# Delta rule attention in a transformer block: value side of each pair moved three passes back, scan split five to two

**Trace summary.** One profiled execution on the slowest core, in us unless ns is written; L12 is line 12 of the kernel. 1 busy time (PEld: TensorE's weight loads), 2 busy tenths in 40 slices (PEclk: granted clock), 3 DMA queues, 4 the chain that ended last, 5 costly groups with the idle time before them and its releaser, 6 DMA issues. The chain is left out here.

```text
span 2137.4 us, 39723 instructions; the slowest of 8 cores (2113.8 to 2137.4 us)
## 1 busy us (share of the span) xinstructions
PE 1767.6 (83%) x12352; PEld 997.1 (47%) x12352; DVE 1115.4 (52%) x2419; ACT 809.3 (38%) x1661; POOL 613.7 (29%) x1325
## 2 busy tenths in 40 slices
PE   8999969888657766869998999999989998846874
PEld 3444424443323333435555555555555555535552
DVE  0554366677556662435655565555555554523136
ACT  1111126765646663324344443434344433412011
POOL 1101101111034441045433454533344533340000
PEclk9999979998888997889999999999999999955987
DMA  8000015100000001011111111111101111122700
GB/s 224 20 20 1 0 47 170 40 31 31 16 9 1 1 1 53 5 40 45 40 43 46 25 33 46 41 43 44 39 19 46 44 41 24 26 89 63 219 0 10
DMA packets 140637, 92.75 MB, mean 43 GB/s; under 512 B 109968, under 2 KB 119312, under 8 KB 137104
## 3 DMA queue, kind: packets, MB, share of 16 engines
q1 hardware_dynamic: 138704, 80.50, 14.4%
q10 hardware_dynamic: 1728, 9.71, 1.5%
HBM read 80.75 MB, written 8.91 MB: 42 GB/s over the span
## 5 line engine op out<-in xcount | busy, mean ns | idle before, releaser
L1388 PE MATMUL bank<-da_x_t,da_weights 128*128 128x512 f32 x1024 | 520.2, 634 | 28.0 <-DVE da_conv_q L1983 23.1
L1915 DVE SCALAR_TENSOR_TENSOR da_conv<-bank,da_taps,da_conv 128x511 f32<-128x511 f32 (+2 forms) x384 | 286.8, 747 | 131.8 <-ACT da_conv L1655 104.8
L1388 PEld LDWEIGHTS bank<-da_x_t,da_weights 128*128 128x128 f32 x1024 | 181.2, 196 | 181.6 <-issue 172.2
L1839 POOL TENSOR_TENSOR da_outer_product<-da_blocks_inv,da_blocks_in 128x126 f32<-128x126 f32 (+22 forms) x496 | 174.0, 351 | 194.2 <-DMA da_blocks_in<-da_grams 125.4
L1843 POOL TENSOR_TENSOR da_blocks_inv<-da_blocks_inv,da_outer_product 128x126 f32<-128x126 f32 (+22 forms) x496 | 183.5, 370 | 75.1 <-POOL da_outer_product L1839 6.1
L1812 POOL TENSOR_TENSOR da_roots<-da_eps_sums,columns 128x8 f32<-128x8 f32 x32 | 52.4, 1639 | 331.3 <-DVE da_eps_sums L1938 331.3
L1655 ACT ACTIVATE da_conv<-bank,da_taps 128x512 f32<-128x512 f32 x128 | 87.9, 686 | 95.1 <-PE bank L1388 95.1
L542 ACT ACTIVATE xa_probs<-bank,xa_neg_max 128x512 f32<-128x512 f32 x128 | 87.0, 684 | 79.3 <-DVE xa_neg_max L626 76.5
L626 DVE TENSOR_REDUCE xa_neg_max<-bank 128x1 f32<-128x512 f32 x128 | 82.3, 685 | 64.8 <-PE bank L463 64.7
L2002 DVE SCALAR_TENSOR_TENSOR da_state<-da_state,da_decay_end,bank 128x128 f32<-128x128 f32 x192 | 57.3, 339 | 95.4 <-PE bank L1495 95.4
L473 PE MATMUL bank<-squares,xa_probs 128*128 128x128 f32 x512 | 75.7, 293 | 34.2 <-DVE xa_probs_t L638 30.7
(11 more groups left out here) (346 smaller groups left out, 3320.2 us busy)
## 6 DMA issues: line engine op xcount, KB each, us to landing
da_weights<-qkvz_dram SPq DMA_DIRECT2D x16, 1024.0 KB, 6.1
da_blocks_in<-da_grams SPq DMA_DIRECT2D x32, 256.0 KB, 4.0
raw<-gate_t_dram ACTq DMA_DIRECT2D x4, 1408.0 KB, 14.8
x_tok<-x_dram SPq DMA_DIRECT2D x1, 4096.0 KB, 26.5
xa_ctx_tok<-ctx_dram SPq DMA_DIRECT2D x16, 256.0 KB, 2.9
xa_ctx_t<-ctx_tiles_dram SPq DMA_DIRECT2D x16, 256.0 KB, 2.7
da_grams<-x_tok SPq DMA_DIRECT2D x128, 32.0 KB, 1.7
da_inverses<-da_blocks_inv SPq DMA_DIRECT2D x32, 128.0 KB, 3.0
```

The lines of the kernel that those rows point to most:

```text
L1388: mm = pe.matmul(project_bank[s][:, :], weights[h % 2][:, c, K + n, :], x_t[:, c, b, :], start=c == 0, stop=c == KT - 1)
L1839: pool.tensor_tensor(product, blocks_inv[:, below, j:j + 1].to_broadcast(shape), blocks_in[:, j:j + 1, 0:j].to_broadcast(shape), ALU.mult) \
L1915: dve.scalar_tensor_tensor(conv[s][:, k:SEQ], project_bank[s][:, 0:SEQ - k], taps[:, h, (K + n) * TAPS + 3 - k:(K + n) * TAPS + 4 - k], co ...
```

**Timings so far.**

| what | before |
|---|---|
| time, median of 3 runs | 2141.93 us (2138.63 to 2148.98) |
| profiled execution, its own time | 2138.94 us |
| its span, slowest core (1) | 2137.4 us |
| spans of the eight cores | 2113.8 to 2137.4 us |
| TensorE busy | 1767.6 us (83%) |
| VectorE busy | 1115.4 us (52%) |
| ScalarE busy | 809.3 us (38%) |
| GpSimd busy | 613.7 us (29%) |
| first and last projection product of the delta stage (core 1) | 838.8 us, 1856.1 us |

**Computes.**

```python
mixed = silu(causal_conv(hidden @ W_qkv, conv_w))   # 4 taps, depthwise
q, k, v = split(mixed); q = l2norm(q) * DK ** -0.5; k = l2norm(k)
beta = sigmoid(hidden @ W_b)
g = -exp(A_log) * softplus(hidden @ W_a + dt_bias)
for t in range(512):                                # state S: 128 x 128
    S = S * exp(g[t])
    delta = (v[t] - k[t] @ S) * beta[t]
    S = S + outer(k[t], delta)
    o[t] = q[t] @ S
o = rms_norm(o * silu(hidden @ W_z)) * norm_weight
y = o @ W_out
```

**Modification.** The value projection, its convolution and SiLU, the turning of keys and values, and the gate product move from `a` to `n`, three passes behind the key projection; values are turned at the start of the next pass (`r`). The weights come in two transfers (query and key, value and gate). The scan takes chunks 0 to 4 forward and 6 and 5 backward. Token buffers shrink from 5 to 2 and value buffers from 4 to 2. The first passes hold other set-up steps. The order on ScalarE and VectorE is rewritten to match. TensorE's loop, and the core of the rest:

```diff
-    LAST = Q8 - 1
-    Q, K, V, Z = range(4)
+    LAST, AHEAD = Q8 - 1, 5
+    Q, K = V, Z = range(2)
...
-    KEYS, TOKENS, VALUES, GRAMS, SCALES, HEADS = 5, 5, 4, 4, 8, 3
+    KEYS, TOKENS, VALUES, GRAMS, SCALES, HEADS = 5, 2, 2, 4, 8, 3
...
+                def bank_free(it, s):
+                    pe.wait_ge(*dve_keys.now(min(it - 1, PAIRS - 1), f"tap3_{s}"))
+                    pe.wait_ge(*dve_values.now(it - 1 - SOLVED, f"tap3_{s}"))
+                    if s == 0:
+                        pe.wait_ge(*dve_query.now(min((it - 1) // 2, H - 1), "tap3"))
+                        pe.wait_ge(*act_gate.now((it - 1 - SOLVED) // 2, "z"))
...
                 def products_forward(i):
                     pe.wait_ge(*act_blocks.now(i, "new"))
                     pe.wait_ge(*dve_gram.now(min(i + SOLVED, PAIRS - 1), "n_t"))
-                    for c in range(4):
+                    pe.wait_ge(*act_turn_k.now(i, "k1"))
+                    for c in range(AHEAD):
...
                 def outputs(i):
-                    pe.wait_ge(*dve_scan.now(i, "reach4"))
+                    pe.wait_ge(*dve_scan.now(i, f"state{AHEAD - 1}"))
+                    pe.wait_ge(*act_turn_v.now(i, "v1"))
```

VectorE's pass:

```diff
                 for it in range(PAIRS + SOLVED + 1):
                     a, n, r = it, it - SOLVED, it - SOLVED - 1
                     if has(r):
                         carry(r, 0)
                         reaches(r, LAST)
+                    if 0 < a < PAIRS:
+                        taps_k(a, 0)
+                    if it % 2 == 1 and has(a):
+                        query_norms(a // 2)
+                    if has(r):
                         remain(r, 1)
                         back(r, 6)
-                    if has(a):
-                        conv_taps(a, 0, 0, "k")
-                    if it % 2 == 0 and has(a - 1):
-                        query_norms(a // 2 - 1)
-                    if has(n):
-                        turned_inverse(n)
-                    if has(r):
                         carry(r, 1)
                         reaches(r, 6)
                     if has(a):
-                        conv_taps(a, 1, 0, "k")
+                        taps_k(a, 1)
                     if has(r):
                         remain(r, 2)
                         back(r, 5)
                     if has(n):
                         own_keys(n)
-                    if has(a):
-                        conv_taps(a, 0, 1, "v")
                     if has(r):
                         carry(r, 2)
                         reaches(r, 5)
+                    if has(n):
+                        turned_inverse(n)
                     if has(a):
                         gram_sums(a)
+                        scaled_gram(a)
                     if has(r):
                         remain(r, 3)
-                        back(r, 4)
+                    if has(n):
+                        taps_v(n, 0)
+                    if has(n):
+                        taps_v(n, 1)
+                    if has(r):
+                        carry(r, 3)
                     if has(n):
                         own_weights(n)
-                    if has(a):
-                        scaled_gram(a)
                     if has(r):
-                        carry(r, 3)
-                        reaches(r, 4)
-                    if has(a):
-                        conv_taps(a, 1, 1, "v")
+                        remain(r, 4)
                     if has(a) and a % 2 == 0:
                         taps_q(a // 2)
+                    if has(r):
+                        carry(r, 4)
                     if has(r):
                         output(r)
```

More of the change, by code:

```diff
@@ L1152, in delta_attention @@
             t_, a_t = sb("t", [P, Q8, Z0]), sb("a_t", [P, Q8, Z0])
-            forward, backward = sb("forward", [P, 4, P]), sb("backward", [P, S, 3, OWN])
+            forward, backward = sb("forward", [P, AHEAD, P]), sb("backward", [P, S, LAST - AHEAD, OWN])
             p_own, y_own = sb("p_own", [P, OWN]), sb("y_own", [P, OWN])
@@ L1188, in delta_attention @@
             own_in = sem("own_in")
[L1190 to L1197, removed]
+            pe_keys, pe_values = Steps(sem("pe_keys"), each("k_", S)), Steps(sem("pe_values"), each("v_", S))
+            act_keys, act_values = (Steps(sem(f"act_{n}"), [f"{m}_{s}" for s in range(S) for m in ("tap", "silu")]) for n in ("keys", "values"))
+            dve_keys, dve_values = (Steps(sem(f"dve_{n}"), [f"tap{k}_{s}" for s in range(S) for k in (1, 2, 3)]) for n in ("keys", "values"))
+            pe_gram = Steps(sem("pe_gram"), ["gram"])
+            pe_turn_k, pe_turn_v = Steps(sem("pe_turn_k"), ["k0", "k1"]), Steps(sem("pe_turn_v"), ["v0", "v1"])
+            act_turn_k, act_turn_v = Steps(sem("act_turn_k"), ["k0", "k1"]), Steps(sem("act_turn_v"), ["v0", "v1"])
             dve_gram = Steps(sem("dve_gram"), ["masked", "sums", "eps", "inv", "scales", "n_t"])
@@ L1310, in _ @@
                 for h in range(2):
-                    weights_of(h)
+                    key_weights_of(h)
+                for h in range(2):
+                    value_weights_of(h)
                 for it in range(PAIRS + 2):
                     if it % 2 == 0 and 2 <= it // 2 + 1 < H:
-                        weights_of(it // 2 + 1)
+                        key_weights_of(it // 2 + 1)
+                    if it % 2 == 1 and 2 <= it // 2 < H:
+                        value_weights_of(it // 2)
                     if it % 2 == 1 and has(it - 3):
@@ L1379, in project, with project_k @@
+                def project_k(i, s, steps):
                     h, b = at(i, s)
                     for c in steps:
[L1381 to L1387, removed]
@@ new lines, in project_v @@
+                def project_v(i, s, steps):
+                    h, b = at(i, s)
+                    for c in steps:
+                        if c == 0:
+                            pe.wait_ge(value_weights_in[h % 2], 16 * (h // 2 + 1))
+                            if has(i + SOLVED):
+                                pe.wait_ge(*dve_keys.now(i + SOLVED, f"tap3_{s}"))
+                            else:
+                                bank_free(i + SOLVED, s)
+                        mm = pe.matmul(project_bank[s][:, :], value_weights[h % 2][:, V, c, :], x_t[:, c, b, :],
+                                       start=c == 0, stop=c == KT - 1)
+                        if c == KT - 1:
+                            mm.then_inc(*pe_values.step(f"v_{s}"))
@@ L1400, in gram @@
                             mm = pe.matmul(gram_bank[rows(s), chunk(c)], keys(i, s, c), keys(i, s, c), start=True, stop=True)
-                    mm.then_inc(*pe_turn.step("gram"))
+                    mm.then_inc(*pe_gram.step("gram"))
                 def turn_k(i, half):
-                    pe.wait_ge(*(act_turn.now(i, "k0") if half else act_turn.now(i - 1, "v1")))
+                    pe.wait_ge(*(act_turn_k.now(i, "k0") if half else act_turn_v.now(i - 1, "v1")))
                     for c in range(4):
                         mm = pe.transpose(turn_bank[:, c * P:(c + 1) * P], k_feat[i % KEYS][:, 4 * half + c, :, :].rearrange("p s n -> p (s n)"), ident)
-                    mm.then_inc(*pe_turn.step(f"k{half}"))
+                    mm.then_inc(*pe_turn_k.step(f"k{half}"))
                 def turn_v(i, half):
@@ L1476, in products_backward @@
                     pe.wait_ge(*dve_own.now(i, "w"))
-                    for c in range(3):
+                    for c in range(AHEAD, LAST):
                         for s in range(S):
-                            mm = pe.matmul(backward_out[s][:, c, :], k_tok[i % TOKENS][rows(s), 4 + c, :],
-                                           u_both[i % 2][rows(s), 4 + c, :], start=True, stop=True)
+                            mm = pe.matmul(backward_out[s][:, c - AHEAD, :], k_tok[i % TOKENS][rows(s), c, :],
+                                           u_both[i % 2][rows(s), c, :], start=True, stop=True)
                     mm.then_inc(*pe_product.step("backward"))
                 def grow(i, c):
-                    if c:
+                    if c > LAST - AHEAD:
+                        pe.wait_ge(*dve_scan.now(i, f"rhs{c}"))
+                    elif c:
                         pe.wait_ge(*dve_scan.now(i, f"back{LAST - c}"))
@@ L1488, in grow @@
                     else:
+                        pe.wait_ge(*act_turn_v.now(i, "v0"))
                         pe.wait_ge(*act_product.now(i, "backward"))
@@ L1491, in grow @@
                     for s in range(S):
[L1492 to L1495, removed]
+                        mm = pe.matmul(grown[s], forward[rows(s), c, :], rhs[rows(s), :] if c else v_tok[i % VALUES][rows(s), 0, :],
@@ L1496, in grow @@
                                        start=True, stop=True)
+                    if c <= LAST - AHEAD:
+                        for s in range(S):
```

(129 more changed lines are left out.)

212 lines of the change are left out of this document (107 added, 105 removed).

**After the run.** The edit cost 2.5% of the run time.

The changed kernel takes 2196.5 us (median) against 2140.5 us, a ratio of 1.0254 with a 95% interval of 1.0226 to 1.0283: slower.

The account below looks back on a forecast made before the run. The prediction took TensorE to bound the stage in the full passes, so that the sum is of waits: 2142 - 35 (full passes) - 20 (head) + 10 (tail) + 15 (held back) = 2112 us, within 2084 to 2145.

Parts of the forecast that it names:

- The old waits go: Full passes: TensorE's waits before projections, forward products and left blocks, 52.3 us or 2.4 us a pass, should all shrink.
- TensorE's work stays: Full passes: fifth forward step adds two growing products of 0.25 us, drops two reaching ones of 0.17 us; other swaps cancel.
- The head gains 20 us: Head: three passes lose their value projections, 24 us; the wait for the first inverses stays; counted as 20 us.
- The tail costs 10 us, with 15 more held back: Tail: two returning value projections fit TensorE's idle time, the third costs 10 us; 15 us reserved for further loss.
- New waits of 1.2 us a pass: Full passes: fourth recall waits for state 3 behind VectorE's value taps, outputs for state 4; estimated 1.2 us a pass.
- -35 us: Middle: balance of old waits (2.4 us) and new waits (1.2 us), a gain of 1.2 us over 29 full passes.
- The side that was named as the strongest way to lose: Forward scan's TensorE-VectorE alternation costs over 3.4 us a pass, tail eats head's gain: 2171 us; slower by over 0.5%: 0.12.

**Why the prediction was wrong.**

The main cause: in each pass TensorE idles 2.6 us before the products of the turned own scores with the new inverse blocks (`own_turned`), since ScalarE copies the new blocks only after a SiLU and a tap of the value that wait for VectorE, and over the next 4 us TensorE is granted only 0.57 to 0.61 of its clock. With the second value's tap and that copy put ahead of the SiLU, and nothing else changed, the kernel took 2100.4 and 2103.6 us in place of 2196.5. The kernel before took 2134.7 to 2160.2 us beside it. The same order with one further swap (on VectorE, the third state ahead of the second value's taps), which won nothing more, has a ratio to the kernel before of 0.9828 (0.9781 to 0.9874).

Step by step:

- **The old waits go.** The forecast was that the 2.4 us a pass before the next projection, the forward products and the left blocks shrink. Right: none of the three shows from 1060 to 1760 us of the changed kernel.
- **TensorE's work stays.** The forecast was that the fifth forward step and the dropped backward one cancel. Right: the seven groups of products that the new split touches took 7.6 us a pass before and 7.5 after. From 1060 to 1760 us, 22.1 passes before and 20.6 after, the growing products rose from 33.0 / 22.1 = 1.5 to 40.8 / 20.6 = 2.0 us a pass, and the reaching ones fell from 22.6 / 22.1 = 1.0 to 14.2 / 20.6 = 0.7 us. What grew without any change of work, the query and gate products, grew by the clock.
- **The head gains 20 us.** It gained 15.4 us (163.9 to 148.5 us). The wait for the first inverses stayed, as forecast (15.0 us before, 11.7 us after); not foreseen was that TensorE waits 18.1 us there for SiLUs of the keys ahead of the gram products, 2.2 us before the change.
- **The tail costs 10 us, with 15 more held back.** It cost 20.5 us (109.9 to 130.4 us). TensorE's 20.4 us of rest for the last inverses in the kernel before are no longer among its waits there, as forecast; what the rest of the tail costs wasn't taken apart.
- **New waits of 1.2 us a pass.** This is the step that failed. Measured were 66.1 / 20.6 = 3.2 us of idle time a pass, and 1.5 us more in query and gate products (3.5 against 2.0 us), in part at the lower clock, 4.7 us in all. The middle came out at +56.5 us where -35 us was forecast; it alone was off by some 91 us, while head and tail were each off by less than 5 us, in opposite directions.

Two things were overlooked there. The prediction followed VectorE's order alone, to the third and fourth state, and put both late by VectorE's taps; the third state's lateness was real but hidden, because TensorE already stood still ahead of it for ScalarE's copy, a wait that the forecast didn't have at all. When the copy alone was moved ahead, that hidden wait came out at once with 2.4 us, and the kernel stayed at 2194 us. And the price of idle time was counted once, though TensorE pays it twice: after 2.6 us of rest the next 4 us ran at a mean granted clock of 0.61, and the query products took 3.41 in place of 2.07 us. The Trainium skill's page "TensorE: Matmul & The Clock Gate" (section "What's actually happening") says that the clock gate takes only two values, half and full; the trace agrees, as the half microseconds in the middle of such a stretch show 0.50 and those on either side of it 1.00, and its 0.61 is a mean of the two, like the 622 ns for a query record that takes 402 ns at full clock.

The side that was named as the strongest way to lose, VectorE's taps inside the scan's chain at over 3.4 us a pass and 2171 us, was the right family: the same taps delay TensorE, but through ScalarE's copy, and the price came out higher. The added scan step itself was not the loss. Its own wait, before the outputs, is 14.1 / 20.6 = 0.7 us a pass, and with it in place the kernel with the reordered ScalarE beats the kernel before by 31 us or more.

What stays open: the skew with the old split of the scan was not run, so how much of the possible gain belongs to which part isn't known. The tap alone ahead of the SiLU wasn't run either. And the growth of the tail was not taken apart; in the kernel with tap and copy ahead it still took 122.0 us (1802.1 to 1924.1 us), against 109.9 us before.

**What to carry to other kernels.**

When work is moved to another place in a software pipeline, walk every engine's order for the operation that releases the bottleneck: what stands ahead of it in that engine's queue, and when its operands come. A cheap copy that the bottleneck needs goes ahead of any step that waits for a third engine. And look for the second wait hidden behind the first: taking only the first away won nothing here, while a reorder that starts the whole chain earlier took most of both, and the clock's loss with them.

**What the runs showed of the hardware.**

How much a short rest of TensorE costs was not expected. The kernel before had such rests too, before the left blocks of its odd passes, where the row of a group shows only the idle part, 20.3 us from 1060 to 1760 us. In one of them four projection records after 2.45 us of rest took 3.59 us in place of 1.98:

```profile
1331.52 0.69 PE L1435 MATMUL bank<-da_t,x_tok 32*32 32x32 f32 x32 [2.45 <-DVE da_t L1960]
1332.15 3.59 PE L1388 MATMUL bank<-da_x_t,da_weights 128*128 128x512 f32 x4
```

The clock granted there:

```profile
1331.60:1335.70 4.10, 4.10 (x38) 1.52 (x37) 2.70 (x6) 0.75 (x2) 0.00 (x0) 0.59 0.00 0
```

In another, a rest nearly as long cost nothing behind it:

```profile
1207.50 0.69 PE L1435 MATMUL bank<-da_t,x_tok 32*32 32x32 f32 x32 [2.34 <-DVE da_t L1960]
1208.12 1.98 PE L1388 MATMUL bank<-da_x_t,da_weights 128*128 128x512 f32 x4
```

So the length of a rest does not decide alone. The rests of over 1.6 us from 1060 to 1760 us, and the clock granted in the 4 us behind each:

| kernel | rests | their length | with a lowered clock behind them |
|---|---|---|---|
| changed | 20 | 2.5 to 2.9 us | 20 (0.57 to 0.61) |
| copy of the new blocks ahead | 20 | 2.4 to 2.6 us | 19 (0.57 to 0.61) |
| before | 8 | 1.7 to 2.75 us | 6 (0.61 to 0.72) |
| scaled gram behind the first value's taps | 22 | 1.7 us | 12 (0.57 to 0.70) |
| tap, copy and third state ahead | 11 | 1.9 to 2.0 us | 1 (0.71) |

In all other cases of the table the granted clock was 1.00. Why one rest costs the clock and another of the same length doesn't, these rows don't show. Where the rests were 0.91 us or shorter (tap and copy ahead), forward products took 1.31 us and the clock stayed at 1.00:

```profile
1316.00:1320.00 4.00, 3.25 (x52) 2.67 (x48) 0.96 (x3) 1.87 (x8) 0.14 (x1) 1.00 0.65 130
```
